# Two recurrences in one tick loop: gate inputs by half chunks, and a feed-forward read one tick later

## The diff under test

The input products of a gate come in two halves of 32 steps: eight matmuls of 64 columns instead of four of 128. The first halves of r, z, h stand at `i` 25 to 36, the second halves at 44 to 55, those of recurrence 1 at 56 to 63 (both halves). Each half has its own fill of 128 columns (`[P, 2, 32, 2]`), in places B and A; place K is gone. The feed-forward's ACT and DVE steps behind a gate or up product stand one tick later than it, and gate products alternate between `work2` and `work1`. The whole feed-forward has 25 places instead of 24, and `LAG` is 101. The pieces of the experts' weights are dealt anew into the places that are then free: the last split is in tick 968 (893 before), both while recurrence 1 runs.

```diff
-LAG = STEPS + 36
+HALF = STEPS // 2
+LAG = STEPS + 37
...
-    if 0 <= c < NCH and 24 <= i < 36:
-        return ("r", "z", "h")[(i - 24) // 4], c, (i - 24) % 4
-    if 50 <= i < 54 and c + 2 < NCH:
-        return "g1", c + 2, i - 50
+    if 0 <= c < NCH and 25 <= i < 37:
+        return ("r", "z", "h")[(i - 25) // 4], c, 0, (i - 25) % 4
+    if 0 <= c < NCH and 44 <= i < 56:
+        return ("r", "z", "h")[(i - 44) // 4], c, 1, (i - 44) % 4
+    if 56 <= i < 64 and c + 2 < NCH:
+        return "g1", c + 2, (i - 56) // 4, (i - 56) % 4
...
+FILL_B, FILL_A = {}, {}
+for _half, _first in ((0, 29), (1, 48)):
+    FILL_B.update({_first: ("guess", _half), _first + 1: ("r", _half), _first + 4: ("z", _half)})
+    FILL_A.update({_first + 7: ("h", _half), 59 + 4 * _half: ("g1", _half)})
...
-input_bank = lambda t, g, c: t.work[1 + FILLS[g, c] % 2]
+input_bank = lambda t, g, c, half: t.work[2 - FILLS[g, c, half] % 2]
+w1_gate_bank = lambda t, n: t.work[2 - n % 2]
...
-        ins = pe.matmul(bank[:, m * P:(m + 1) * P], t.inp[g][:, k, m * P:(m + 1) * P], t.xf[:, k, chunk_cols(c)],
+        ins = pe.matmul(out, t.inp[g][:, k, m * P:(m + 1) * P], t.xf[:, k, chunk_cols(c)][:, at:at + HALF * B],
...
-            elif n >= 1:
-                pe.wait_ge(s.f_dve, FD * c + 2 * n + (D_MID if up else D_SIG) - 2)
+            elif up and n >= 1:
+                pe.wait_ge(s.f_dve, FD * c + D_MID + 2 * (n - 1))
+            elif n >= 2:
+                pe.wait_ge(s.f_dve, FD * c + D_SIG + 2 * (n - 2))
...
-    for n in range(4):
-        input_products("g1", 0, n)
+    for half in range(2):
+        for n in range(4):
+            input_products("g1", 0, half, n)
...
-            if s2 == 0:
-                pe.wait_ge(s.fill, FILLS["z", c2])
+            if s2 % HALF == 0:
+                pe.wait_ge(s.fill, FILLS["z", c2, s2 // HALF])
...
-        elif i in (5, 7, 9, 11):
-            n = (i - 5) // 2
+        elif i in (6, 8, 10, 12):
+            n = (i - 6) // 2
...
-        elif 16 <= i < 20:
-            n = i - 16
+        elif 18 <= i < 22:
+            n = i - 18
...
-        elif i in (6, 8, 10, 12):
-            n = (i - 6) // 2
+        elif i in (7, 9, 11, 13):
+            n = (i - 7) // 2
             dve.wait_ge(s.f_pe, FP * c + P_UP + 2 * n)
...
-        if fill_at(tau, "K"):
-            if t2 is not None:
-                dve.wait_ge(s.z_act, t2 + 1)
-            fill(*fill_at(tau, "K"))
```

More of the change, by code:

```diff
@@ L140, in ffn1_at @@
     c, i = place_at(tau)
-    return (c, i) if 0 <= c < NCH and i < 24 else None
+    return (c, i) if 0 <= c < NCH and i < 25 else None
 def inputs_at(tau):
     c, i = place_at(tau)
-    if 0 <= c < NCH and 24 <= i < 36:
-        return ("r", "z", "h")[(i - 24) // 4], c, (i - 24) % 4
-    if 50 <= i < 54 and c + 2 < NCH:
-        return "g1", c + 2, i - 50
-    return None
+    if 0 <= c < NCH and 25 <= i < 37:
[4 more added lines that the diff above has]
+        return "g1", c + 2, (i - 56) // 4, (i - 56) % 4
+    return None
+FILL_B, FILL_A = {}, {}
+for _half, _first in ((0, 29), (1, 48)):
+    FILL_B.update({_first: ("guess", _half), _first + 1: ("r", _half), _first + 4: ("z", _half)})
+    FILL_A.update({_first + 7: ("h", _half), 59 + 4 * _half: ("g1", _half)})
 def fill_at(tau, place):
     c, i = place_at(tau)
[L157 to L165, removed]
+    fill = (FILL_B if place == "B" else FILL_A).get(i)
+    if fill is None:
+        return None
+    g, half = fill
+    c += 2 if g == "g1" else 0
+    return (g, c, half) if (0 <= c or g == "g1") and c < NCH else None
 def front_at(tau):
@@ L174, in pads_at @@
 def pads_at(tau):
-    return tau == LAG + STEPS + (NCH - 2) * STEPS + 12
+    return tau == LAG + STEPS + (NCH - 2) * STEPS + 19
 def residual_at(tau):
@@ L181, in residual_at @@
     return (c + 1, i - 26) if i in (26, 27) and c + 1 < NCH else None
-FILLS = {("g1", 0): 1, ("g1", 1): 2}
+FILLS = {("g1", c, half): 2 * c + half + 1 for c in range(2) for half in range(2)}
 for _c in range(NCH):
-    for _g in ("r", "z", "h"):
-        FILLS[_g, _c] = len(FILLS) + 1
+    for _half in range(2):
+        for _g in ("r", "z", "h"):
+            FILLS[_g, _c, _half] = len(FILLS) + 1
     if _c + 2 < NCH:
-        FILLS["g1", _c + 2] = len(FILLS) + 1
+        for _half in range(2):
+            FILLS["g1", _c + 2, _half] = len(FILLS) + 1
 LAYER0_A = dict(zip((1, 2, 3, 4, 5, 6, 7, 8, 9, 10, 11, 12, 13, 14, 15, 16, 17, 18, 19, 22, 24),
@@ L200 @@
                      (("x0", j, m, q) for j in BLOCKS[1:] for m in range(KH) for q in range(2))))
-OPEN_BANKS = {56: "z", 57: "r", 58: "h", 59: "guess"}
+OPEN_BANKS = {44: "z", 45: "r", 46: "h", 47: "guess"}
 VIDEO_BIAS = (30, 31, 32)
 W_SUMS, W_MEAN, W_SCALE = 25, 37, 42
[L205 to L209, removed]
+W_QUANT = range(43, 55)
+PREPARE = 55
+FIRST_PIECES = 58
+FFN1_A = (1, 2, 3, 7, 9, 11, 13, 14, 15, 16, 17, 24)
+FFN1_B = (2, 3, 7, 8, 9, 10, 11, 12, 13, 14, 15, 16, 17)
+FFN1_E, FRONT_E = (4, 6, 8, 10, 12, 18, 19, 20, 21, 22), (0, 4, 5)
 FRONT_A, FRONT_B = (2, 3, 4, 5, 6, 7, 8), (3, 4, 5, 6, 7, 8, 9, 10)
@@ L658, in layer0, with input_products @@
                 ins.then_inc(s.p0, 1)
-    def input_products(g, c, n):
+    def input_products(g, c, half, n):
         m, k = divmod(n, KH)
-        bank = input_bank(t, g, c)
-        if n == 0 and FILLS[g, c] > 2:
-            pe.wait_ge(s.fill, FILLS[g, c] - 2)
-        ins = pe.matmul(bank[:, m * P:(m + 1) * P], t.inp[g][:, k, m * P:(m + 1) * P], t.xf[:, k, chunk_cols(c)],
+        at = half * HALF * B
+        out = input_bank(t, g, c, half)[:, m * P + at:m * P + at + HALF * B]
+        if n == 0 and FILLS[g, c, half] > 2:
+            pe.wait_ge(s.fill, FILLS[g, c, half] - 2)
+        ins = pe.matmul(out, t.inp[g][:, k, m * P:(m + 1) * P], t.xf[:, k, chunk_cols(c)][:, at:at + HALF * B],
                         start=(k == 0), stop=(k == KH - 1))
@@ L787, in beside @@
         elif inputs_at(tau):
-            g, c, n = inputs_at(tau)
-            if (g, n) == ("r", 0):
+            g, c, half, n = inputs_at(tau)
+            if (g, half, n) == ("r", 0, 0):
                 pe.wait_ge(s.x1, c + 1)
+            if (g, half, n) == ("z", 1, 0) and c >= 1:
+                pe.wait_ge(s.fr_dve, RD * (c - 1) + R_LOW)
             if g == "g1" and n == 0:
                 pe.wait_ge(s.d0, len(D0))
-                if c >= 3:
-                    pe.wait_ge(s.fr_dve, RD * (c - 3) + R_LOW)
-            input_products(g, c, n)
+            input_products(g, c, half, n)
         elif ffn1_at(tau):
@@ L837, in tensor_recurrences @@
             if s1 == 0:
-                pe.wait_ge(s.fill, FILLS["g1", c1])
+                pe.wait_ge(s.fill, FILLS["g1", c1, 1])
             if fill_at(tau - 1, "A") and fill_at(tau - 1, "A")[0] == "g1":
@@ L1561, in ffn1_b @@
     def ffn1_b(c, i):
-        w0, w2 = work[0], work[2]
+        w0 = work[0]
         tok = t.tok
@@ L1591, in vector_recurrences @@
     by_expert = lambda a, k: a[:, k].unsqueeze(2).to_broadcast([P, TOPK // 2, NE])
[L1592 removed]
+    EIGHT = (slice(0, TOPK // 2), slice(TOPK // 2, TOPK))
     def pick(k):
@@ L1710, in place_b @@
         if fill_at(tau, "B"):
+            if fill_at(tau, "B")[0] == "z" and LAG <= tau < TICKS:
+                dve.wait_ge(s.z_act, tau - LAG + 1)
             fill(*fill_at(tau, "B"))
@@ L1729, in finish_first @@
             dve.tensor_tensor(t.z_pairs[c % 2][:, at, :, :, 1], h_new, t.leak4, ALU.mult).then_inc(s.leak, 1)
-    fill("g1", 0)
+    for half in range(2):
+        fill("g1", 0, half)
     for tau in range(END):
```

95 lines of the change are left out of this document (48 added, 47 removed).

## The program it belongs to

```python
x = x + ffn1(recurrence1(cond, x))          # layer 1
x = x + moe(recurrence2(cond, x))           # layer 2, 64 experts, 8 per token

# recurrence1
gate  = sigmoid(h @ Wh.T + z_t @ Wz.T + b)
h_new = tanh(h * (1 - alpha) + gate * z_t)

# ffn1, weights and activations quantised per token
bitlinear(silu(bitlinear(x, w_gate)) * bitlinear(x, w_up), w_down)

# recurrence2: xz, xr, xh are seq @ W_z, seq @ W_r, seq @ W for all steps
z  = sigmoid(xz_t + h @ U_z + vz)
r  = sigmoid(xr_t + h @ U_r + vr)
hh = tanh(xh_t + (r * h) @ U + vh)
h_new = (1 - z) * h + z * hh
```

## Baseline

| what | us |
|---|---|
| median of three runs | 3005.35 |
| profiled execution | 3006.01 |
| its span | 3004.5 |
| ticks with recurrence 1 alone, first scan of line 1778 to tick 99 | 137.1 |
| ticks with both, 923 of them from scan to scan | 1798.2 |
| ticks with recurrence 2 alone, 100 of them | 182.8 |

### One profiled run, no edit

The page is one execution under the profiler, slowest core; times in us unless marked ns, Lnnn a source line. Parts: engine busy times, 40 slices in busy tenths (PEclk is TensorE's granted clock), DMA queues, the critical chain, the costliest instruction groups (busy, mean ns, idle before and its releaser), DMA issues.

```text
span 3004.5 us, 149806 instructions
## 1 busy us (share of the span) xinstructions
PE 2691.6 (90%) x59220; PEld 2207.2 (73%) x59220; DVE 2062.3 (69%) x12108; ACT 1596.5 (53%) x8443; POOL 339.6 (11%) x457
## 2 busy tenths in 40 slices
PE   7589999999999999999999999988669999979984
PEld 4468888888889888888888988877546666644331
DVE  6688888777777777777777766665556666665238
ACT  3455555566666666666666655553335555521115
POOL 0000101101011010110101001011034444410000
PEclk7555555555555555555555555555579999979987
DMA  3142323223132221322313220000668665241000
GB/s 131 40 121 86 105 72 100 64 69 94 51 95 84 70 91 51 97 83 69 94 51 97 75 63 18 4 18 23 224 216 253 206 184 176 78 172 56 0 0 28
DMA packets 170138, 270.88 MB, mean 90 GB/s; under 512 B 23353, under 2 KB 125644, under 8 KB 167140
## 3 DMA queue, kind: packets, MB, share of 16 engines
q1 hardware_dynamic: 125524, 202.29, 21.3%
q0 software_dynamic: 15312, 33.67, 3.3%
q10 hardware_dynamic: 28608, 25.35, 3.1%
HBM read 170.77 MB, written 98.70 MB: 90 GB/s over the span
## 4 chain that ended last, share of the span: by engine, by line
PE 78%; DVE 10%; ACT 6%; issue 3%; DMA 1%; SPq 0%; POOL 0%; POOLq 0%; ACTq 0%; DVEq 0%
PE bank_h L676 8%; PE bank_z L676 6%; PE bank_r L676 6%; PE work L676 6%; PE bank_g L676 5%; PE bank_h L685 5%; PE work L666 5%; PE bank_r L685 4%; PE bank_z L685 3%; PE work L898 3%; PE bank_z L898 3%; DVE h_run L1766 3%; ACT hh_run L1208 3%; PE bank_g L685 3%; PE work L923 2%
## 5 line engine op out<-in xcount | busy, mean ns | idle before, releaser
L676 PEld LDWEIGHTS work<-h_run,hi_r 128*128 128x128 f16 x4092 | 230.0, 112 | 250.0 <-DVE h_run L1766 228.2
L676 PE MATMUL work<-h_run,hi_r 128*128 128x2 f16 x4092 | 280.4, 172 | 119.7 <-DVE h_run L1766 116.7
L1766 DVE TENSOR_TENSOR_SCAN h_run<-z_run,hh_run 128x12 f16<-128x12 f32 x1024 | 186.7, 182 | 232.2 <-ACT hh_run L1208 214.6
L1208 ACT ACTIVATE hh_run<-bank_h 128x4 f32<-128x4 f32 x1024 | 179.7, 175 | 299.4 <-PE bank_h L685 299.1
L1189 ACT ACTIVATE r_guess<-work 128x4 f32<-128x4 f32 x1023 | 175.9, 172 | 240.1 <-PE work L676 225.7
L676 PE MATMUL bank_g<-h_hi,hi_g 128*128 128x2 f16 x4092 | 253.0, 166 | 38.5 <-ACT h_hi L1178 36.9
L1747 DVE TENSOR_TENSOR_SCAN rh_run<-r_run,h_run 128x12 f16<-128x12 f32 x1023 | 187.1, 183 | 142.6 <-ACT r_run L1198 82.7
L676 PE MATMUL bank_h<-h_run,hi_h 128*128 128x2 f16 x4092 | 258.5, 167 | 9.2 <-DVE h_run L1744 2.6
L685 PE MATMUL bank_h<-rh_run,hi_h 128*128 128x2 f16 x4092 | 262.9, 168 | 2.8 <-DVE rh_run L1747 1.3
L685 PE MATMUL bank_g<-h_lo,hi_g 128*128 128x2 f16 x4092 | 252.8, 166 | 4.8 <-issue 3.7
L685 PE MATMUL bank_r<-h_run,hi_r 128*128 128x2 f16 x4092 | 254.2, 166 | 0.9 <-DVE h_run L1782 0.8
(11 more groups left out here) (481 smaller groups left out, 7793.6 us busy)
## 6 DMA issues: line engine op xcount, KB each, us to landing
stage<-in_gate_up SPq DMA_DIRECT2D x128, 384.0 KB, 3.6
stage<-in_down SPq DMA_DIRECT2D x128, 192.0 KB
gu_split<-parts SPq DMA_DIRECT2D x64, 384.0 KB
gu_ring<-gu_split SPq DMA_DIRECT2D x64, 384.0 KB
xt<-x_rows ACTq DMA_DIRECT2D x191, 128.5 KB, 2.7
x_rows<-zero_rows SPq DMA_DIRECT2D x64, 257.0 KB, 3.3
yk<-y_rows SPq DMA_DIRECT2D x16, 1024.0 KB, 4.8
dn_split<-parts SPq DMA_DIRECT2D x64, 192.0 KB
```

Source lines behind the costliest of these rows:

```text
L676: ins = pe.matmul(o[:, m, step, :], w[:, k, m * P:(m + 1) * P], hi(k), start=False, stop=False, skip_group_check=True)
L1208: act.activation(two(t.hh_run[:, :, 1]), gate_in(t.h, c2, s2), ACT.Tanh, scale=scale_of["h"]).then_inc(s.hh_act, 1)
L1766: dve.tensor_tensor_scan(t.h2_run[:, 0:3 * KH * B], threes(t.z_run), threes(t.hh_run), 0.0, ALU.mult, ALU.add).then_inc(s.h2hi, 1)
```

## Timing with the edit

New time over old: 0.9937, so faster.

| | median, us | runs | from to |
|---|---|---|---|
| before | 3005.2 | 4 | 3004.9 to 3006.9 |
| changed | 2986.7 | 4 | 2985.0 to 2987.5 |

The ratio is 0.9937, with a 95% interval from 0.9919 to 0.9954: 18.5 us faster. The forecast was 2984.5, so it is 2.2 us off and inside its range. The profiled execution of the changed kernel took 2986.55 us, its span 2985.2, against 3004.5 before.

The account below looks back on a forecast made before the run. A serial chain hopping between engines bounds the kernel, with 113.7 us over a 1.825 us tick floor. Terms -19.9 + 6.5 - 8.4 - 1.3 + 1.3 + 1.0 = -20.8 gave 2984.5 us, range 2973 to 2996.

Parts of the forecast that it names:

- gates, without the long stall: Gate-product ticks: sigmoid reading one tick later removes 14.1 us of waiting; 4.2 stays in 40 ticks following a weight split.
- ups and turns: Up-product ticks and turning the quantised middle: reading one tick later removes 7.6 and 2.4 us.
- products, with the fills in place A: Input products: 460 half ticks cost 59.7 us against 53.2 for 224 wholes, +6.5; earlier, shorter h fill -1.3.
- splits in empty ticks, and beside other front pieces: Ticks after a weight split without another listed piece: 149 become 20, each had cost 0.065, so -8.4 us.
- long stall: PE's unexplained 3.72 us idle in chunk 13 after the last split: may go (2981) or another come (2988).
- one tick more: LAG 101 adds a tick of each recurrence alone and takes one with both: +1.3 us.
- ahead of the loop: Eight half products replace four whole ones before the loop: between 0 and +1.8, taken as +1.0 us.
- the split tick's 0.10: Tick after one dealt a weight split: four small matmuls behind the small h product; 0.105 stays in 40 gate ticks.
- the rival that reading later frees nothing: ACT's 0.47 us sigmoid would delay r's guess, or place A's r*h, wherever it stands: 3004 us; nothing freed, chance 0.04.
- The logits were the right row for the price: Half products priced like logits ticks (f32 128x128 weight, 64 columns): 0.075 over the floor, 0.18 behind a split.
- the bound that the prediction gave from the Trainium skill's rule on loads: Load time goes by the weight's columns alone, so a half costs a whole: +56 us, 3034; slower, chance 0.04.
- The +5 of the rival: Half fills uncovered: 56 fills in place A cost 0.09 each, 2991 us; with feed-forward half freed, chance 0.11.

Follow-up runs that it names:

- e1: Kernel before with only the feed-forward's readers moved one tick later (LAG 101), input products and fills whole: 2982.1 us, ratio 0.9923.
- e3: Changed kernel with every half product computed over all 128 columns, 64 of them for nothing, same weight load: 3031.4 us, ratio 1.0087.
- e4: Changed kernel (table loads bounded) with the PE's four hi matmuls of g1 ahead of the small h product in every tick, also behind a split: 2953.0 us.
- e2: Changed kernel (table loads bounded) with the feed-forward read in its own tick again (LAG 100), so half products and fills alone: 3003.8 us, ratio 0.9991.
- e5: Changed kernel (table loads bounded) without the PE's repeated waits for z and h fills at step 32 of recurrence 2, except last chunk: 2982.4 us.
- e6: Changed kernel (table loads bounded) with the ring's tile-data fetches spread out, each waiting for recurrence 2 to reach step 880 + 10 per fetch: 2980.5 us.

## Afterwards

### Why the prediction was right

The terms, by the kind of tick (predicted, then measured as the difference of the two profiled executions, whose spans differ by 19.3 us; the measured terms add up to 19.1):

| term | predicted | measured |
|---|---|---|
| gates, without the long stall | -9.9 | -9.9 |
| ups and turns | -10.0 | -9.6 |
| products, with the fills in place A | +6.5 - 1.3 | +7.0 |
| splits in empty ticks, and beside other front pieces | -8.4 | -11.0 |
| long stall | 0 | +0.6 |
| all other ticks | 0 | 0.0 |
| one tick more | +1.3 | +1.8 |
| ahead of the loop | +1.0 | +0.5 |
| after the last scan of h | 0 | +1.5 |

The two large terms of the feed-forward came out to 0.4 us. That the sum is within 2 us is partly luck: products with their fills came out 1.8 dearer, the splits 2.6 cheaper.

**Feed-forward.** Right in mechanism and size: the wait was for the product, not for the engine, and what stays is the split tick's 0.10. e1 shows it by itself, and the rival that reading later frees nothing falls.

**Halves.** The logits were the right row for the price, and e3 shows why: columns. By the load alone, the bound that the prediction gave from the Trainium skill's rule on loads ("TensorE: Matmul & The Clock Gate", section LDWEIGHTS), the changed kernel would have equalled e3, whose stretch is 47 us longer. The prediction found that rule borne out by two f32 rows alone. Other rows of the kernel before do not bear it out: an f16 weight of 128 columns loads in 104 ns, where the f32 ones of the earlier trace rows take 312 (by line, 290 to 1985 us).

```profile
L676 PEld LDWEIGHTS bank_z<-h_run,hi_z 128*128 128x128 f16 x3476 | 159.9, 104 | 0.0
```

**Splits elsewhere.** Right that they vanish into ticks that are longer anyway. Of the -11.0, split ticks gave 9.1; the rest are plain ticks with the same pieces, which the sum had left as they were. What failed is a step that was not taken: the 0.065 to 0.11 was priced as something that a split costs. It was the price of one order on the PE, and e4 removes it. With it, the halves' balance was small (e2, 3.2 us by the stretch, with a stall 0.6 longer), as the sum said: +6.5 - 8.4 - 1.3.

**Fills.** Of the -1.3 some -0.9 came. In the kernel before, a tick with the fill of h took 0.09 more than its neighbours (2.10 against 2.01, behind a split 2.21 against 2.11) and one with g1's 0.03. Now the first half of h costs 0.05 (2.06 against 2.01); the other halves in place A cost nothing. The next tick's PE waits for that first half, and whether the 0.05 is a late fill or the wait itself, as in e5, was not tested. The +5 of the rival did not come. So the row's +7.0 against 5.2 is not the fills: at the usual tick lengths the products went up by 7.0, not 6.5, and scattered longer product ticks add some 0.9.

**One tick more.** The stretch with recurrence 2 alone grew by 2.3 us, 0.5 more than a tick at the floor. e1, with LAG 101 and whole products, grew by 2.2, so this is not the halves; its cause stays open. Within the stretch with both, LAG 101 puts step 32 on place 5, where a repeated wait shows (e5, 1.1 us); it is in the row "all other ticks", where other ticks balance it. The prediction looked at what the new waits wait for and not at what a wait costs that is long satisfied.

**The long stall** moved with the last split, as the rival named it, and came back in about its old size, so the sum stood. e6 shows its cause as far as the transfers. The 1.5 us after the last scan are left unexplained; over all kernels that stretch lies between 833.9 and 838.8, so it is within what the kernels of this study differ by.

### What to carry to other kernels

When a surcharge in a trace always comes with one feature, look at the engine's order in those ticks before pricing the feature: four matmuls on the wrong side of a wait cost more than the whole change gained. A reader in the tick of its maker holds up what is queued behind it, and one tick later it is free. Splitting a piece pays only where each part fits beside other work, so take that slack from the trace first: here the halves gained nothing that could be told with the hole and 6 to 8 us without it.

### What the runs showed of the hardware

- A wait on the PE for something long past still cost 0.06 us between two groups; the two such waits of a tick together cost 0.07 to 0.12 of it (e5).
- The load of an f32 128x128 weight takes 312 ns in the rows whether 64 or 128 columns follow, that of an f16 one 104; the two matmuls of an f32 product cost the tick 0.107 us more with 128 columns (e3).
- With the DMA engines busy throughout the 5 us ahead of it (share 1.05, 261 GB/s), the PE stopped for 3.71 us without a wait for anything that the profile shows, and did not when the same fetches were spread out (e6). In the first 2 us of that idle time the profile has one packet on the instruction queue. That the PE waited for its instructions behind the burst would fit; it was not tested and stays open.
